# A ring of five split weight groups, and nine of sixteen weight parts split ahead of the expert stage

## The chip, the cores and the metric

The kernel runs on all 8 cores of one Trainium2 chip, four on each of its two dies. Each core works alone on one of the eight sequences for everything after the first layer; no core waits for another. A core has five engines with queues of their own: TensorE (PE, matmuls), VectorE (DVE), ScalarE (ACT), GpSimd (POOL) and SyncE (SP, here the queue that issues the transfers). They wait for each other by semaphores only. SBUF is the on-chip memory of 128 partitions, PSUM the matmul accumulators. The metric is the device time of the slowest core in microseconds (us).

## What is computed

x is (8, 375, 128). Three layers follow each other; this is the reference, cut:

```python
h = tdnn(x, W, b, gamma, beta)              # 5-tap convolution, batch norm over all 8 sequences, relu: (8, 371, 128)
h = h + mamba(layernorm(h))                 # selective scan: 256 channels, 16 states, recurrence over 371 tokens
h = h + experts(layernorm(h))

def experts(x, w1, b1, w2, b2, router_w, router_b):
    probs = softmax(x @ router_w + router_b)                 # 64 experts
    top_w, top_idx = top_k(probs, 42)
    comb = scatter(softmax(top_w), top_idx)                  # (tokens, 64)
    h = gelu(einsum('td,edh->teh', x, w1) + b1)              # every expert, hidden 256
    y = einsum('teh,ehd->ted', h, w2) + b2
    return einsum('ted,te->td', y, comb)
```

All in float32. Each core computes the convolution of all eight sequences for the batch norm's moments, and the rest for its own sequence of T = 371 tokens.

## The kernel before

Large products are made of float16 pieces: an operand is cut into a high half and a low half (the rest that the high half leaves), and a product is three matmuls, high by high, low by high and high by low.

**Weights.** The 64 experts are 8 groups of 8. Each group has two weight parts, p = 2 grp for w1 and p = 2 grp + 1 for w2, so there are 16 parts of 128 x 2048 float32 (1 MB). SP loads part p into stage[p % 3] (L301), once the part three before it has been split. A split is two instructions: `split_high` writes the float16 high half (L249 on ScalarE, L252 on VectorE), `split_low` subtracts it from the scaled original (L258, VectorE). Both go into `w_split[grp % W_RING]`, a ring of four groups; a group's slot is free when the group four before it is done on TensorE (`down_done`). Parts 0 to 2 have their high half on ScalarE in the first stage. Part 3 is on VectorE ahead of the scan. Part 4 has its high half on ScalarE and its low half on VectorE, both behind the scan (L679, L918). Parts 5 to 15 are VectorE's, inside the expert loop: a high or a low half in every second step from step 3, the last in step 45 (L1001 to L1004).

**The scan.** For each of 16 states n, ScalarE makes the decay `dA` (L671, four buffers), TensorE casts the B row into PSUM, VectorE multiplies it (L884) and scans (L903, hs), GpSimd weighs the result with the C row (L354, L357, hc), and TensorE adds hc up (L479). The last weighings are shared: VectorE makes the second half of states 13 and 14 and both of 15 (L890). Then come a product with a gate (L913), a layer norm and a projection, and `h2` on GpSimd (L363).

**The routing.** A second normalisation on VectorE (`newton`: L828, L830, L834) gives x3; TensorE makes the router's logits (L522). Then a chain of small VectorE instructions of 192 columns finds the 42 largest and the weights: x_lo (L938), qn (L943), maxima (L965), replacements (L969), six steps of a polynomial for the exponential (L955), mask and normalisation (L973 to L988). TensorE flips the result into `comb` (L575), and `spread` (L550) gives each group its factors in PSUM.

**The expert loop.** 64 steps of two blocks of 128 hidden units, eight steps to a group. `up(n)` is six matmuls into PSUM (L533, L534, L540), ScalarE's gelu makes m (L707), VectorE multiplies m by the spread weights (L997), a float16 copy m_hi is made (L713 on ScalarE; L1000 on VectorE for the first three), GpSimd makes `m_lo` = m - m_hi (L371, 61 of the 64 steps; VectorE the last ones, L1008), and `down(n)` is six more matmuls into one accumulator (L559, L560, L563). The order on TensorE is written out: eight ups ahead of the weights' arrival, then one down after each up, with ups running 13 to 6 steps ahead (`ahead_of`). m has 16 buffers, m_hi and m_lo six each. Every engine does its instructions in the order they are written.

Of the kernel before, what the change touches and what calls it, by code (L numbers as in the profile page):

```python
# [15 lines left out]
F16 = mybir.dt.float16  # L16
# [6 lines left out]
P = 128  # L23
# [68 lines left out]
W_RING = 4  # L92
# [7 lines left out]
DVE_LOWS = [STEPS - 4, STEPS - 2, STEPS - 1]  # L100
COMB_AT = 8
EARLY_PARTS = 5
# [3 lines left out]
def build(nc, x, tok_w, cols_in, mats_in, conv_rows, dt_row, rb_in, sel_in, w1, w2, out):  # L106
    with ExitStack() as kept:
# [17 lines left out]
        in_hi, in_lo = (sb(n, [P, MIX_TAPS, INNER], F16) for n in ("in_hi", "in_lo"))  # L125
        z_T = sb("z_T", [P, INNER])
        dt_T = sb("dt_T", [P, HALVES, INNER])
        diag_d = sb("diag_d", [P, HALVES, P])
        out_g, out_c, out_cc = (sb(n, [P, HALVES, DIM]) for n in ("out_g", "out_c", "out_cc"))
# [10 lines left out]
        y0, y_cen, h1, h1_bias = (sb(n, [P, T]) for n in ("y0", "y_cen", "h1", "h1_bias"))  # L140
# [930 lines left out]
```

## Time and profile before

| | us |
|---|---|
| median of 3 runs | 265.81 (265.17 to 266.44) |
| span of the profiled execution, slowest core (core 1) | 265.0 |
| spans of the eight cores | 261.3 to 265.0 |
| busy in that span: TensorE, VectorE, ScalarE, GpSimd | 235.8, 219.9, 164.0, 156.7 |
| GpSimd's m_lo (L371, 61) | 128.0 |
| VectorE's low halves (L258, 16) and high halves (L252, 12) | 49.3, 28.2 |
| ScalarE's high halves (L249, 4), 1.91 each | 7.6 |

The execution under the profiler has no other time of its own than this span, from its first instruction to its last; it lies 0.8 us under the median of the runs. A row of the timeline is: start, duration, engine, line, operation, output <- inputs, shape, and in brackets how long the engine was idle before and what ended that. A duration includes time in which an instruction was issued but could not go on. "PEclk" is the clock that TensorE was granted as a share of full speed, 2.4 GHz. A few matmul records can be missing.

### The profile page before, as it was taken

Reading aid. Unit: us, or ns where it says so; the run is one execution under the profiler, and the core shown is the slowest. Engines: PE = TensorE matmul, PEld = TensorE weight load, DVE = VectorE, ACT = ScalarE, POOL = GpSimd, SP = SyncE. Lnnn points to the kernel's source line nnn. Section 1 sums busy time; section 2 is a strip of 40 time slices with the busy share of each in tenths; the row PEclk is TensorE's granted clock in tenths of the full one; section 3 lists DMA queues with packets and bytes.
Section 4 is the critical chain, followed back from the end, with each engine's and each line's share of the span. In section 5 each row is a group of like instructions: output and inputs, shape, how many; then the busy total and the mean of one; then the engine's idle time right before and its main releaser. Section 6 shows DMA issues by size and latency. Waiting matters only on the chain.

```text
span 265.0 us, 3316 instructions; the slowest of 8 cores (261.3 to 265.0 us)
## 1 busy us (share of the span) xinstructions
PE 235.8 (89%) x1139; PEld 126.9 (48%) x1139; DVE 219.9 (83%) x263; ACT 164.0 (62%) x282; POOL 156.7 (59%) x101
## 2 busy tenths in 40 slices
PE   7939997996888889999999999998886977989994
PEld 3614543542433435455555555554543544556662
DVE  2309967899999996586999999999999999994454
ACT  4204624895444731579778677675856857698980
POOL 1000000034666730100589999999999999999971
PEclk9975888888888888888888888899999999999999
DMA  7979470022333571400004413431441300000000
GB/s 156 189 171 333 163 302 2 0 65 85 77 74 79 53 282 69 158 4 0 0 2 158 158 26 136 158 110 51 158 158 28 134 0 1 0 2 0 0 2 29
DMA packets 6818, 23.68 MB, mean 89 GB/s; under 512 B 770, under 2 KB 4242, under 8 KB 4754
## 3 DMA queue, kind: packets, MB, share of 16 engines
q1 hardware_dynamic: 6802, 23.48, 29.4%
q8 instruction: 9, 0.15, 0.2%
q14 instruction: 7, 0.06, 0.1%
HBM read 23.26 MB, written 0.21 MB: 89 GB/s over the span
## 4 chain that ended last, share of the span: by engine, by line
PE 40%; issue 28%; DVE 16%; POOL 6%; DMA 5%; ACT 2%; SPq 2%; DVEq 0%
DVE hs L903 9%; POOL m_lo L371 6%; PE pair L391 5%; DMA x_all<-x_dram 5%; PE pair L540 4%; PE pair L534 4%; PE pair L533 4%; PE ysum L563 4%; PE ysum L559 4%; PE ysum L560 4%; DVE pair L884 4%; PE pair L426 1%; PE pair L435 1%; PE ysum L479 1%; PE pair L280 1%
## 5 line engine op out<-in xcount | busy, mean ns | idle before, releaser
L371 POOL TENSOR_TENSOR m_lo<-m,m_hi 128x742 f16<-128x742 f32 x61 | 128.0, 2134 | 19.9 <-DVE m_hi L1000 17.5
L707 ACT ACTIVATE m<-pair,cols 128x371 f32<-128x371 f32 x126 | 64.9, 570 | 9.0 <-PE pair L540 7.8
L997 DVE TENSOR_TENSOR m<-m,pair 128x742 f32<-128x742 f32 x64 | 56.5, 918 | 12.7 <-ACT m L707 10.0
L713 ACT CAST m_hi<-m 128x742 f16<-128x742 f32 x61 | 49.0, 811 | 25.3 <-DVE m L997 25.3
L258 DVE SCALAR_TENSOR_TENSOR w_split<-stage,w_split 128x2048 f16<-128x2048 f32 x16 | 49.3, 3082 | 0.0
L533 PE MATMUL pair<-x_hi,w_split 128*128 128x371 f16 x126 | 42.7, 341 | 2.1 <-ACT m L707 2.1
L534 PE MATMUL pair<-x_hi,w_split 128*128 128x371 f16 x126 | 42.8, 341 | 0.0
L560 PE MATMUL ysum<-m_hi,w_split 128*128 128x371 f16 x128 | 42.6, 334 | 0.0
L559 PE MATMUL ysum<-m_hi,w_split 128*128 128x371 f16 x128 | 42.6, 335 | 0.0
L563 PE MATMUL ysum<-m_lo,w_split 128*128 128x371 f16 x128 | 32.3, 335 | 8.3 <-POOL m_lo L371 7.9
L540 PE MATMUL pair<-x_lo,w_split 128*128 128x371 f16 x126 | 32.4, 341 | 0.0
L354 POOL TENSOR_TENSOR hc<-hs,cs 128x742 f32<-128x742 f32 x13 | 21.2, 1633 | 13.5 <-DVE hs L903 13.5
L252 DVE TENSOR_SCALAR w_split<-stage 128x2048 f16<-128x2048 f32 x12 | 28.2, 2348 | 0.0
L479 PE MATMUL ysum<-hc,mats 128*128 128x371 f32 x64 | 27.2, 561 | 0.9 <-DVE hc L890 0.9
L671 ACT ACTIVATE dA<-delta,a_neg 128x370 f32<-128x370 f32 x32 | 17.3, 595 | 16.1 <-DVE hs L903 15.6
L903 DVE TENSOR_TENSOR_SCAN hs<-dA,pair 128x742 f32<-128x742 f32 x16 | 27.0, 1690 | 0.0
L563 PEld LDWEIGHTS ysum<-m_lo,w_split 128*128 128x128 f16 x128 | 11.6, 100 | 20.6 <-POOL m_lo L371 13.8
L533 PEld LDWEIGHTS pair<-x_hi,w_split 128*128 128x128 f16 x126 | 13.0, 103 | 12.4 <-ACT m L707 3.2
L479 PEld LDWEIGHTS ysum<-hc,mats 128*128 128x128 f32 x64 | 13.4, 221 | 9.5 <-issue 4.6
L540 PEld LDWEIGHTS pair<-x_lo,w_split 128*128 128x128 f16 x126 | 12.9, 103 | 9.1 <-DVE x_lo L938 0.5
L560 PEld LDWEIGHTS ysum<-m_hi,w_split 128*128 128x128 f16 x128 | 13.0, 101 | 8.5
L559 PEld LDWEIGHTS ysum<-m_hi,w_split 128*128 128x128 f16 x128 | 12.9, 101 | 8.5
(203 smaller groups left out, 260.2 us busy)
## 6 DMA issues: line engine op xcount, KB each, us to landing
stage<-w_dram SPq DMA_DIRECT2D x16, 1024.0 KB, 5.0
cs<-c_rows SPq DMA_DIRECT2D x16, 185.5 KB, 3.1
x_all<-x_dram SPq DMA_DIRECT2D x8, 187.5 KB, 10.0
mats<-mats_dram SPq DMA_DIRECT2D x1, 688.0 KB, 8.8
tap_rows<-conv_rows_dram SPq DMA_DIRECT2D x1, 384.0 KB
tw<-tok_w_dram SPq DMA_DIRECT2D x1, 320.0 KB, 2.8
sel<-sel_dram SPq DMA_DIRECT2D x1, 256.0 KB, 9.5
out_dram<-sq SPq DMA_DIRECT2D x1, 185.5 KB, 2.2
```

The source lines that it names most:

```text
L258: dve.scalar_tensor_tensor(out=w_split[grp % W_RING][:, 1, layer, :], in0=stage[p % STAGES][:], scalar=WSCALE, in1=w_split[grp % W_RING][: ...
L371: pool.tensor_tensor(m_lo[n % SPLIT_BUFS][:], m[n % BUFS][:], m_hi[n % SPLIT_BUFS][:], ALU.subtract).then_inc(signal["m_lo_made"], 1)
L533: pe.matmul(into, weights(0, 0, grp, k), x_hi[:], start=True, stop=False)
L534: pe.matmul(into, weights(1, 0, grp, k), x_hi[:], start=False, stop=False)
L540: pe.matmul(into, weights(0, 0, grp, k), x_lo[:], start=False, stop=True).then_inc(signal["up_done"], 1)
L559: pe.matmul(sum_bank[:, 0:T], weights(0, 1, grp, 2 * j + h), m_hi[n % SPLIT_BUFS][:, h, :], start=False, stop=False)
L560: pe.matmul(sum_bank[:, 0:T], weights(1, 1, grp, 2 * j + h), m_hi[n % SPLIT_BUFS][:, h, :], start=False, stop=False)
L563: last = pe.matmul(sum_bank[:, 0:T], weights(0, 1, grp, 2 * j + h), m_lo[n % SPLIT_BUFS][:, h, :], start=False, stop=(n == STEPS - 1 and h ...
L707: act.activation(m[n % BUFS][:, h, :], up_banks(n)[h][:, 0:T], ACT.Gelu, scale=-1 / (XSCALE * WSCALE), bias=col["b1"][:, k:k + 1]).then_in ...
L713: act.copy(m_hi[n % SPLIT_BUFS][:], m[n % BUFS][:]).then_inc(signal["m_hi_made"], 1)
L903: dve.tensor_tensor_scan(hs[n % SCANS][:].rearrange("p h t -> p (h t)"), dA[n % DECAYS][:].rearrange("p h t -> p (h t)"), bx[n % CASTS], 0 ...
L997: dve.tensor_tensor(m[n % BUFS][:], m[n % BUFS][:], halves_of(spread_bank[1 - grp % 2][:, 0:T]), ALU.mult).then_inc(signal["m_made"], 1)
```

## The change

`W_RING` goes from 4 to 5. Nine parts instead of five are split ahead of the expert loop: parts 4, 5 and 6 have their high half made by ScalarE between the decays of states 7, 10 and 12; parts 5 and 6 have their low half on GpSimd behind its last weighing; parts 7 and 8 are split on GpSimd alone, behind h2. For parts 5 to 8 GpSimd subtracts without scaling, so the staged weights are first scaled in place and then copied to float16, two instructions instead of one. VectorE keeps the low half of part 4 where it was. In the loop VectorE splits the seven parts 9 to 15, at steps given by a table, the last in step 36, and makes the m_lo of steps 7, 15, 23, 31, 39, 47 and 55 three steps after their turn. SP issues seven loads instead of five ahead of the C rows. To make room, tiles used only before the expert stage share their memory with it, and `pos`, `e_abs`, `chain` and `quad` lie in the scan's hs and hc tiles. The semaphores of the halves are now one for each engine. TensorE's instructions are the same in number and order.

```diff
-W_RING = 4
+W_RING = 5
...
-DVE_LOWS = [STEPS - 4, STEPS - 2, STEPS - 1]
+DVE_LOWS = [*range(7, STEPS - 8, 8), STEPS - 4, STEPS - 2, STEPS - 1]
 COMB_AT = 8
-EARLY_PARTS = 5
+EARLY_PARTS = 9
+HIGHS = {"act": [0, 1, 2, 4, 5, 6], "dve": [3, *range(9, 16)], "pool": [7, 8]}
+LOWS = {"dve": [0, 1, 2, 3, 4, *range(9, 16)], "pool": [5, 6, 7, 8]}
+SCALED_PARTS = [5, 6, 7, 8]
+LOW_LAG = 3
+LOOP_SPLITS = {5: ("high", 9), 7: ("low", 9),
+               **{at: (what, p) for p, first in ((10, 12), (11, 16), (12, 21), (13, 25), (14, 30), (15, 34))
+                  for at, what in ((first, "high"), (first + 2, "low"))}}
...
+        def scaled_high(eng, p):
+
+            staged(eng, p)
+            if eng is nc.scalar:
+                eng.activation(stage[p % STAGES][:], stage[p % STAGES][:], ACT.Copy, scale=WSCALE).then_inc(signal["scaled_made"], 1)
+            else:
+                eng.tensor_scalar(stage[p % STAGES][:], stage[p % STAGES][:], WSCALE, None, ALU.mult).then_inc(signal["scaled_made"], 1)
+            eng.wait_ge(signal["scaled_made"], SCALED_PARTS.index(p) + 1)
+            if eng is nc.scalar:
+                eng.copy(hi_part(p), stage[p % STAGES][:]).then_inc(signal["w_hi_act"], 1)
+            else:
+                eng.tensor_copy(hi_part(p), stage[p % STAGES][:]).then_inc(signal["w_hi_pool"], 1)
+
+        def scaled_low(pool, p):
+            hi_ready(pool, p)
+            pool.tensor_tensor(lo_part(p), stage[p % STAGES][:], hi_part(p), ALU.subtract).then_inc(signal["w_lo_pool"], 1)
...
-            for p in range(ahead):
+            for p in range(7):
                 load(p)
...
+            scaled_low(pool, 5)
+            scaled_low(pool, 6)
             pool.wait_ge(signal["addend_made"], 1)
             pool.wait_ge(signal["h1_bias_made"], 1)
             pool.tensor_tensor(h2[:], addend, h1_bias[:], ALU.add).then_inc(signal["h2_made"], 1)
+            for p in (7, 8):
+                scaled_high(pool, p)
+                scaled_low(pool, p)
...
             for n in range(STATES):
+                if n == 7:
+                    split_high(act, 4)
+                if n in (10, 12):
+                    scaled_high(act, 5 + (n - 10) // 2)
...
-            for p in range(4, EARLY_PARTS):
-                split_high(act, p)
...
+                if n in LOOP_SPLITS:
+                    what, p = LOOP_SPLITS[n]
+                    (split_high if what == "high" else split_low)(dve, p)
+                if n - LOW_LAG in DVE_LOWS[:-3]:
+                    low_split(n - LOW_LAG)
```

GpSimd from the weighings to the end of its work, before (y is h2's tile):

```order
L354 TENSOR_TENSOR hc<-hs,cs 128x742 x13
L357 TENSOR_TENSOR hc<-hs,cs 128x371 x2
L363 TENSOR_TENSOR y<-quad,h_bias 128x371
L371 TENSOR_TENSOR m_lo<-m,m_hi 128x742 x61
L107 UNCONDITIONAL_BRANCH
```

And now:

```order
L403 TENSOR_TENSOR hc<-hs,cs 128x742 x13
L406 TENSOR_TENSOR hc<-hs,cs 128x371 x2
L302 TENSOR_TENSOR w_split<-stage,w_split 128x2048 x2
L414 TENSOR_TENSOR y<-hc,h_bias 128x371
L293 TENSOR_SCALAR stage<-stage 128x2048
L298 CAST w_split<-stage 128x2048
L302 TENSOR_TENSOR w_split<-stage,w_split 128x2048
L293 TENSOR_SCALAR stage<-stage 128x2048
L298 CAST w_split<-stage 128x2048
L302 TENSOR_TENSOR w_split<-stage,w_split 128x2048
L425 TENSOR_TENSOR m_lo<-m,m_hi 128x742 x54
```

Two instructions of 2048 columns have come in ahead of h2 and six behind it; seven m_lo have gone.

VectorE in the expert loop from step 7, before; m is the product of a step:

```order
L252 TENSOR_SCALAR w_split<-stage 128x2048
L997 TENSOR_TENSOR m<-m,pair 128x742 x2
L258 SCALAR_TENSOR_TENSOR w_split<-stage,w_split 128x2048
L997 TENSOR_TENSOR m<-m,pair 128x742 x2
L252 TENSOR_SCALAR w_split<-stage 128x2048
L997 TENSOR_TENSOR m<-m,pair 128x742 x2
```

And now, from the low half of part 9 in step 7 to the low half of part 11 in step 18:

```order
L284 SCALAR_TENSOR_TENSOR w_split<-stage,w_split 128x2048
L1052 TENSOR_TENSOR m<-m,pair 128x742 x3
L1044 TENSOR_TENSOR m_lo<-m,m_hi 128x742
L1052 TENSOR_TENSOR m<-m,pair 128x742 x2
L280 TENSOR_SCALAR w_split<-stage 128x2048
L1052 TENSOR_TENSOR m<-m,pair 128x742 x2
L284 SCALAR_TENSOR_TENSOR w_split<-stage,w_split 128x2048
L1052 TENSOR_TENSOR m<-m,pair 128x742 x2
L280 TENSOR_SCALAR w_split<-stage 128x2048
L1052 TENSOR_TENSOR m<-m,pair 128x742 x2
L284 SCALAR_TENSOR_TENSOR w_split<-stage,w_split 128x2048
```

An m_lo has come in between, and the halves stand two or three steps apart in places of the table's choosing.

## Rows read from the trace of the kernel before

**Rows 1.** The view of the cores: the two dies.

```profile
die 0 (median of its cores): 263.5 us, clock 0.877
die 1 (median of its cores): 262.6 us, clock 0.854
```

**Rows 2.** Busy time by stretch, core 1; columns as in its first line.

```profile
core 1: us, PE busy (x) PEld busy (x) DVE busy (x) ACT busy (x) POOL busy (x), PEclk, DMA share, GB/s
139.00:172.00 33.00, 32.95 (x174) 18.53 (x172) 33.00 (x24) 23.96 (x42) 33.00 (x16) 0.81 0.37 128
...
173.00:206.00 33.00, 27.11 (x164) 15.10 (x162) 33.00 (x22) 21.93 (x39) 33.00 (x15) 1.00 0.32 110
...
232.00:262.00 30.00, 29.14 (x183) 17.73 (x183) 18.73 (x21) 24.36 (x42) 25.59 (x17) 1.00 0.00 1
```

**Rows 3.** The page, part 5: busy, mean ns of one, idle before, releaser.

```profile
L371 POOL TENSOR_TENSOR m_lo<-m,m_hi 128x742 f16<-128x742 f32 x61 | 128.0, 2134 | 19.9 <-DVE m_hi L1000 17.5
...
L671 ACT ACTIVATE dA<-delta,a_neg 128x370 f32<-128x370 f32 x32 | 17.3, 595 | 16.1 <-DVE hs L903 15.6
```

**Rows 4.** Timeline, GpSimd, 158 to 168: start, duration (us), instruction.

```profile
158.41 1.59 POOL L371 TENSOR_TENSOR m_lo<-m,m_hi 128x742 f16<-128x742 f32 x1
159.96 2.58 POOL L371 TENSOR_TENSOR m_lo<-m,m_hi 128x742 f16<-128x742 f32 x1
...
164.05 3.64 POOL L371 TENSOR_TENSOR m_lo<-m,m_hi 128x742 f16<-128x742 f32 x1
```

**Rows 5.** Timeline, VectorE: splits with GpSimd idle, and in the loop.

```profile
44.20 2.29 DVE L258 SCALAR_TENSOR_TENSOR w_split<-stage,w_split 128x2048 f16<-128x2048 f32 x1
46.40 1.22 DVE L252 TENSOR_SCALAR w_split<-stage 128x2048 f16<-128x2048 f32 x1
...
158.59 2.50 DVE L252 TENSOR_SCALAR w_split<-stage 128x2048 f16<-128x2048 f32 x1
161.00 1.75 DVE L997 TENSOR_TENSOR m<-m,pair 128x742 f32<-128x742 f32 x2
162.68 3.56 DVE L258 SCALAR_TENSOR_TENSOR w_split<-stage,w_split 128x2048 f16<-128x2048 f32 x1
```

**Rows 6.** Timeline, GpSimd and then VectorE, 52 to 54.5.

```profile
52.38 0.49 POOL L340 CAST bc<-rest 64x371 bf16<-64x371 f32 x1 [17.21 <-DVE rest L866]
52.95 1.07 POOL L342 TENSOR_TENSOR bc<-rest,bc 32x371 bf16<-32x371 f32 x1
...
52.51 0.76 DVE L858 SCALAR_TENSOR_TENSOR chain<-quad,chain 128x371 f32<-128x371 f32 x1 [0.27 <-ACT quad L653]
53.19 1.23 DVE L858 SCALAR_TENSOR_TENSOR chain<-quad,chain 128x371 f32<-128x371 f32 x1
```

**Rows 7.** Timeline at the scan's end: ScalarE, GpSimd, VectorE.

```profile
93.15 1.91 ACT L249 ACTIVATE w_split<-stage 128x2048 f16<-128x2048 f32 x1
...
93.50 0.97 POOL L357 TENSOR_TENSOR hc<-hs,cs 128x371 f32<-128x371 f32 x1 [0.79 <-DMA cs<-c_rows]
95.93 1.19 POOL L357 TENSOR_TENSOR hc<-hs,cs 128x371 f32<-128x371 f32 x1 [1.45 <-DVE hs L903]
...
97.81 1.43 DVE L890 TENSOR_TENSOR hc<-hs,cs 128x371 f32<-128x371 f32 x3
```

**Rows 8.** Timeline of SP's queue, 90 to 107, and the page, part 6.

```profile
90.68 15.62 SPq L301 DMA_DIRECT2D stage<-w_dram  x3
...
stage<-w_dram SPq DMA_DIRECT2D x16, 1024.0 KB, 5.0
```

**Rows 9.** Timeline, GpSimd, 110 to 112.

```profile
110.36 0.84 POOL L363 TENSOR_TENSOR y<-quad,h_bias 128x371 f32<-128x371 f32 x1 [13.25 <-DVE quad L929]
```

**Rows 10.** Timeline, VectorE, 112 to 118.

```profile
112.25 0.55 DVE L828 TENSOR_TENSOR first<-quad,r 128x371 f32<-128x371 f32 x1 [1.97 <-ACT r L628]
...
113.38 0.55 DVE L834 SCALAR_TENSOR_TENSOR x<-step,first 128x371 f32<-128x371 f32 x1
...
117.79 0.35 DVE L955 SCALAR_TENSOR_TENSOR ew<-ew,qn 128x192 f32<-128x192 f32 x1
```

More of the change, by code:

```diff
@@ L242, in build, with hi_part, lo_part, hi_ready @@
         PARTS = 2 * GROUPS
+        def hi_part(p):
+            return w_split[p // 2 % W_RING][:, 0, p % 2, :]
+        def lo_part(p):
+            return w_split[p // 2 % W_RING][:, 1, p % 2, :]
+        def hi_ready(eng, p):
+            by = next(e for e in HIGHS if p in HIGHS[e])
+            eng.wait_ge(signal["w_hi_" + by], HIGHS[by].index(p) + 1)
+        def lo_ready(eng, p):
+            by = next(e for e in LOWS if p in LOWS[e])
+            eng.wait_ge(signal["w_lo_" + by], LOWS[by].index(p) + 1)
@@ L255, in split_low @@
         def split_low(dve, p):
[L256 to L260 removed]
+            hi_ready(dve, p)
+            dve.scalar_tensor_tensor(out=lo_part(p), in0=stage[p % STAGES][:], scalar=WSCALE, in1=hi_part(p),
+                                     op0=ALU.mult, op1=ALU.subtract).then_inc(signal["w_lo_dve"], 1)
@@ L267, in high_ready, with low_ready @@
                 eng.wait_ge(signal["m_hi_made"], n - FIRST_HIGHS + 1)
+        def low_ready(eng, n):
+            if n in DVE_LOWS:
+                eng.wait_ge(signal["m_lo_last"], DVE_LOWS.index(n) + 1)
+            else:
+                eng.wait_ge(signal["m_lo_made"], n + 1 - sum(k < n for k in DVE_LOWS))
         def up_banks(n):
@@ L312, in _ @@
                 sp.dma_start(cs[n % CS][:], c_rows[n:n + 1, :].broadcast_to([P, T])).then_inc(c_in[n % CS], 16)
-            for p in range(ahead, PARTS):
+            for p in range(7, PARTS):
                 load(p)
@@ L702, in gelu @@
             def gelu(n):
-                after(act, signal["m_lo_made"], n - BUFS + 1)
+                if n >= BUFS:
+                    low_ready(act, n - BUFS)
                 for h in range(2):
@@ L988, in _, with low_split @@
             dve.tensor_tensor(cw[:, :, 1, :], cw[:, :, 0, :], cw_hi[:], ALU.subtract).then_inc(signal["cw_lo_made"], 1)
-            todo = [(split, p) for p in range(EARLY_PARTS, PARTS) for split in (split_high, split_low)]
+            def low_split(n):
+                high_ready(dve, n)
+                dve.wait_ge(signal["down_done"], n - SPLIT_BUFS + 1)
+                dve.tensor_tensor(m_lo[n % SPLIT_BUFS][:], m[n % BUFS][:], m_hi[n % SPLIT_BUFS][:], ALU.subtract
+                                  ).then_inc(signal["m_lo_last"], 1)
             for n in range(STEPS):
@@ L1000, in _ @@
                     dve.tensor_copy(m_hi[n % SPLIT_BUFS][:], m[n % BUFS][:]).then_inc(signal["m_hi_first"], 1)
[L1001 to L1009 removed]
+                if n in LOOP_SPLITS:
[3 more added lines that the diff above has]
+                    low_split(n - LOW_LAG)
+            for n in DVE_LOWS[-3:]:
+                low_split(n)
             dve.wait_ge(signal["h2_made"], 1)
```

105 lines of the change are left out of this document (44 added, 61 removed).

## The prediction

> **What bounds the kernel now.** I read the cores first. The slowest core, core 1, spans 265.0 us, 0.8 under the median of the runs, 265.81; sums below are made against 265.0 and 0.8 is added at the end. Die 0 has a mean granted clock of 0.877, die 1 of 0.854, yet die 1 is not the longer one [rows 1]. So the clock of the matmuls does not set the time. The busy time by stretch says the same for the expert stage: core 1 issues 174 matmuls in 33 us at a granted clock of 0.81 and 164 in the next 33 us at 1.00, while VectorE and GpSimd are busy for all 33 us of both [rows 2]. GpSimd's 61 subtractions of L371 take 128.0 us [rows 3].
>
> Two timelines show why they take 2.1 us each. Alone, one takes 1.59 us, and the next starts 1.55 us later (158.41, then 159.96). Next to a VectorE split it takes 2.58 or 3.64 [rows 4]. The splits take 1.22 and 2.29 us while GpSimd is idle, 2.50 and 3.56 in the loop [rows 5]. One engine stands still until the other's instruction ends: a high half holds GpSimd up for 1.0 us (2.58 less 1.59), a low half for 2.05. Four steps of the loop therefore cost 4 x 1.55 + 1.0 + 2.05 = 9.25 us, 2.31 a step. The reader should see an exclusive resource, whose total is the sum of both engines' uses of it.
>
> Before the expert stage the chain that ended last runs over VectorE: scans, the last weighings (97.81), the normalisations, the routing [rows 7, 10]. GpSimd is all but idle in 97 to 127. That idle time is where the change puts work.
>
> **Scan: ScalarE takes parts 4, 5 and 6.** Five ScalarE instructions of 2048 columns at 1.91 us [rows 7] = 9.6 us, against 1.91 taken from behind the scan. ScalarE idles 16.1 us ahead of the decay exponentials, and four decays may be ahead of the scan [rows 3]. An insertion of two is 3.8 us, and four periods of 2.43 us (93.50 to 95.93 [rows 7]), less the exponentials' 1.2 each, leave 4.9. I cost it at 0; without the decays made ahead it would be up to 2.6. SP's two earlier loads (parts 5 and 6) go out before the C rows; that is one megabyte of 5.0 us ending near the store of the C rows [rows 8], bounds 0 to 1, taken as 0.
>
> **Behind the scan: GpSimd's low halves 5 and 6.** They follow the last weighing on GpSimd with nothing to wait for. No row has this size. From 371 columns in 0.84 us [rows 9] and 742 in 1.59 [rows 4] a subtraction of 2048 takes 1.59 + 1306 x 0.75/371 = 4.2 us (an estimate; 4.4 in proportion to 742 columns). The first starts where the last weighing ends, 95.93 + 1.19 = 97.1. VectorE's three last weighings, due at 97.81 and done in 1.43 us [rows 7], read two tiles of SBUF, as do the instructions that wait in rows 6. The first of them waits until 101.3. Then whose turn is it? At 52.95 GpSimd's subtraction was issued while VectorE's quadratic step of 52.51 ran, and it went ahead of VectorE's next step, issued at 53.19, which took 1.23 us instead of some 0.5 [rows 6]. So they alternate: first weighing until 101.8, GpSimd's second subtraction until 106.0, then weighings two and three until 107.0. Before, they ended at 99.2. TensorE had some 0.6 us of matmuls still to catch up then, so the chain moves by **+7.2 us**. Bounds: +3.5 if VectorE's three go as one block, +8.
>
> The Trainium skill (SBUF — State Buffer, SBUF: two separate sides) calls the shared port pair an exclusive lock held for the whole instruction, where the loser fully blocks. Rows 4 to 6 agree up to 1.6 us of GpSimd work; none has a 4.2 us instruction. If the two engines shared bandwidth in proportion instead, this term would be about 1.5 us in place of 7.2.
>
> **In the routing: parts 7 and 8 on GpSimd.** h2 stands at 110.36 and takes 0.84 [rows 9]. The third late load of before, which is part 7, was issued 15.3 us after 90.68, at 106.0, and lands 5.0 us later, at 111.0 [rows 8]. All of this moves with the 7.2, so I keep the clock of before. From 111.3 GpSimd has for each part a scaling, a cast and a subtraction. The first two have one input: the cast of 371 columns took 0.49 [rows 6], so 2048 lie between 1.5 (with 0.15 us of start-up) and 2.7 (in proportion); I take 2.0. Together 2 x (2.0 + 2.0 + 4.2) = 16.4 us. VectorE's chain in the same time [rows 10]:
> The scaling holds L828 (112.25) until 113.3. The cast then holds L834 (113.38) until 115.7, so x3 ends 2.3 late, and the first expert matmuls with it. The subtraction of part 7 holds L938 until 120.4. The scaling of part 8 holds L943 until 122.9, its cast the first step of L955 until 125.2, and its subtraction the second step of L955 until 129.8. That one began at 117.79. From there on GpSimd is done and the rest of the routing runs as before: **+12.0 us** on the combine weights and on everything behind them. With 1.5 for a one-input instruction it is 10, with 2.7 it is 15. TensorE has eight up products (9.2 us) to fill this, and then waits; they were work done ahead in both kernels.
>
> After gaps of 4 to 6 us the granted clock may be 0.50 for a while, as nothing in this window shows; it costs at most some 5 us of slower matmuls on the chain, below nothing is excluded as a gap speeds nothing there. I take +1.0.
>
> **In the expert stage.** Removed from the loop: four parts, 4 x 3.05 us of GpSimd's waiting; and seven m_lo of 1.55 us go to VectorE, at the 0.84 to 0.91 of its product of the same size [rows 5]. GpSimd's total falls from 128 to 54 x 1.55 + 7 x 3.05 + 7 x 0.85 = 111 us. But TensorE is right behind. A step is 12 matmuls. From 139 to 172 the clock was 0.81 and TensorE was busy for 32.95 of 33.00 with 174 matmuls [rows 2]: at 0.81 it cannot go faster than 12 x 0.189 = 2.27 us and an eighth of a spread, 2.29. And the splits are not thinned out between steps 12 and 36: six pairs in 24 steps, as before one in four, with VectorE's own m_lo beside them and with a wait on down_done in each group's first. VectorE needs there 24 x 0.84 + 6 x 3.5 + 3 x 0.85 = 44 us plus 15 waits of about 0.8, 56 us, which is 2.3 a step too. So up to step 36 nothing is gained. The gain is that the last split stands at step 36 and not at 45. From 232 to 262 TensorE was the bound, 183 matmuls in 29.1 us, 0.159 each at 1.00 [rows 2]. The nine steps, nine downs and eight ups and a spread, are 103 matmuls: 16.4 us instead of 9 x 2.31 = 20.8. That is 4.4, and with 0.02 a step in the 33 before, 5.1; I take **-5 us**. Bounds -9 (no VectorE queueing) and 0 (VectorE late after each burst: high, low, high, low and an m_lo within six steps).
>
> Sum: 265.0 + 7.2 + 12.0 + 1.0 - 5.0 = 280.2; with 0.8, **281.0 us**.
>
> **Rivals.**
> (A) The other side, faster. A long GpSimd instruction does not keep VectorE out for its length, so the early parts are really hidden in GpSimd's idle time. Places: 97.8 and 112 to 130. Price then: the stage's -5, 260.8 us. It decides once the two delays together are under 5 us. For it: no row has a GpSimd instruction over 1.6 us alone, and GpSimd is idle there. Against it: all pairs of rows 4 to 7 fit whole-instruction blocking.
> (B) VectorE keeps the port when its instructions stand back to back. Then only one GpSimd instruction is in front of the weighings: +3.5 in place of 7.2. The routing has a semaphore wait between most instructions, so its 12 hardly changes: 277.3 us. Against it: 52.95 to 54.42 [rows 6].
> (C) TensorE's new gaps bring the granted clock to 1.00 before the loop begins. Then steps 3 to 11, with one pair only, run near 1.9 instead of 2.31: -3.5, 277.5 us. For it: core 1 went to 1.00 at about 172 while busy, with no gap [rows 2].
> (D) The clock stays at 0.81 to the end. The tail from step 36, 272 matmuls, then costs 272 x (0.189 - 0.159) = 8.2 more: 289.2 us. For it: TensorE is now less held up inside the loop. Against it: on core 1 the clock rose with TensorE 32.95 of 33.00 busy [rows 2]. The Trainium skill (TensorE: Matmul & The Clock Gate, Part 1: The HAM clock gate) says a die with three or more cores at dense matmuls is held at 13/16 of the clock while the load lasts; by that rule alone, this case would be the forecast, while the trace shows 0.81 given up under load.
>
> **How the numbers follow.** Forecast 0.60 (281), A 0.12 (261), B 0.12 (277), C 0.08 (277.5), D 0.08 (289). All the bounds together reach from 265.8 + 3.5 + 10 - 9 = 270 to 265.8 + 8 + 15 + 5 = 294, but not all will lie on one side. The range 269 to 291 leaves out A and a few per cent at the ends. What this measurement can tell from no change is about 0.5%, 1.3 us. Faster by more than that: A, 0.12. Within it: 0.02, the part of A whose delays come near 5 us. Slower: 0.86.
>
> **What the changed profile would show.** Step one: two GpSimd instructions w_split<-stage,w_split behind the last hc, over 4 us each, and VectorE's three last weighings taking some 9 us in place of 1.43. If they take under 3, A holds; about 5, B. Step two: L828, L834, x_lo, qn and two steps of ew each lengthened, the first product m 19 us later; GpSimd busy for some 17 us of 118 to 138. Step three: m_lo at 1.6, 2.6 and 3.6 us up to step 36, then 1.6 throughout; matmuls 0.159 us apart behind it. Wrong would be a first product m less than 5 us late, or an expert loop over 9 us shorter.

## The result, and the profile after

The changed kernel takes 282.06 us (median of 4 runs, 279.12 to 291.62) against 266.03 before (265.17 to 266.44): a ratio of 1.059, 95% interval 1.055 to 1.063. The longest run, 291.62, is one in which two cores of a die were granted a clock of 0.78 and took some 9 us longer than any other; here and below ratios leave such slow runs out, while medians and ranges include them. Slower, as forecast (281.0). The profiled execution took 282.69 us. Its slowest core is again core 1, with a span of 280.9 us where it was 265.0.

The view of the cores, the two dies, against [rows 1]:

```profile
die 0 (median of its cores): 277.7 us, clock 0.849
die 1 (median of its cores): 277.6 us, clock 0.836
```

The page, part 5, of after; its first line answers to the first of [rows 3]. L284 and L280 are VectorE's low and high halves of weight parts, L1044 the m_lo that VectorE took over:

```profile
L425 POOL TENSOR_TENSOR m_lo<-m,m_hi 128x742 f16<-128x742 f32 x54 | 105.8, 1972 | 27.0 <-ACT m_hi L763 17.4
...
L284 DVE SCALAR_TENSOR_TENSOR w_split<-stage,w_split 128x2048 f16<-128x2048 f32 x12 | 30.5, 2543 | 0.0
...
L1044 DVE TENSOR_TENSOR m_lo<-m,m_hi 128x742 f16<-128x742 f32 x10 | 13.5, 1357 | 10.5 <-ACT m_hi L763 10.5
...
L280 DVE TENSOR_SCALAR w_split<-stage 128x2048 f16<-128x2048 f32 x8 | 14.8, 1853 | 3.8 <-PE ysum L611 3.8
```

GpSimd's m_lo total fell from 128.0 to 105.8 us, its idle time rose from 19.9 to 27.0: GpSimd is relieved in the loop. The loss stands ahead of it. GpSimd's timeline of core 1, 92 to 152 (start, us, instruction), answers to [rows 7, 9]:

```profile
94.70 1.18 POOL L406 TENSOR_TENSOR hc<-hs,cs 128x371 f32<-128x371 f32 x1 [1.45 <-DVE hs L953]
95.85 8.37 POOL L302 TENSOR_TENSOR w_split<-stage,w_split 128x2048 f16<-128x2048 f32 x2
118.01 0.84 POOL L414 TENSOR_TENSOR y<-hc,h_bias 128x371 f32<-128x371 f32 x1 [13.79 <-DVE hc L979]
119.16 5.37 POOL L293 TENSOR_SCALAR stage<-stage 128x2048 f32<-128x2048 f32 x1 [0.31 <-DMA stage<-w_dram]
124.59 1.89 POOL L298 CAST w_split<-stage 128x2048 f16<-128x2048 f32 x1
126.57 4.24 POOL L302 TENSOR_TENSOR w_split<-stage,w_split 128x2048 f16<-128x2048 f32 x1
130.89 5.36 POOL L293 TENSOR_SCALAR stage<-stage 128x2048 f32<-128x2048 f32 x1
136.32 1.89 POOL L298 CAST w_split<-stage 128x2048 f16<-128x2048 f32 x1
138.30 4.06 POOL L302 TENSOR_TENSOR w_split<-stage,w_split 128x2048 f16<-128x2048 f32 x1
```

And VectorE's timeline of the same core, 94 to 150, answers to the last of [rows 7] and to [rows 10]:

```profile
94.97 1.70 DVE L953 TENSOR_TENSOR_SCAN hs<-dA,pair 128x742 f32<-128x742 f32 x1
96.58 8.50 DVE L940 TENSOR_TENSOR hc<-hs,cs 128x371 f32<-128x371 f32 x3
...
119.90 3.30 DVE L878 TENSOR_TENSOR first<-hc,r 128x371 f32<-128x371 f32 x1 [1.97 <-ACT r L676]
123.12 0.53 DVE L880 SCALAR_TENSOR_TENSOR step<-pair,r0sq 128x371 f32<-128x371 f32 x1
...
126.03 0.86 DVE L988 TENSOR_TENSOR x_lo<-x,x_hi 128x371 f16<-128x371 f32 x1
...
127.01 4.02 DVE L993 SCALAR_TENSOR_TENSOR qn<-ex,wrec 128x192 f32<-128x192 f32 x1
...
131.57 3.17 DVE L1005 SCALAR_TENSOR_TENSOR ew<-qn 128x192 f32<-128x192 f32 x1
...
135.25 0.34 DVE L1005 SCALAR_TENSOR_TENSOR ew<-ew,qn 128x192 f32<-128x192 f32 x1
...
136.77 1.66 DVE L1005 SCALAR_TENSOR_TENSOR ew<-ew,qn 128x192 f32<-128x192 f32 x1
...
138.75 3.82 DVE L1005 SCALAR_TENSOR_TENSOR ew<-ew,qn 128x192 f32<-128x192 f32 x1
...
148.95 0.93 DVE L1052 TENSOR_TENSOR m<-m,pair 128x742 f32<-128x742 f32 x1 [3.24 <-PE pair L598]
```

And the three weighings of 96.58 one by one (the view of the tile hc, core 1: shortest, median and longest in ns, then the starts of the first and the last):

```profile
L940 DVE TENSOR_TENSOR hc<-hs,cs x3: 532/3728/4393, 96.6 to 104.5; 128x371 f32<-128x371 f32 x3
```

The reader should lay the timelines over each other. A 0.35 us step of 192 columns takes 3.82 because it was issued at 138.75, inside the subtraction of 138.30, and ends just behind it. The three weighings take 8.50 us instead of 1.43: the first (3.73) waits for GpSimd's first subtraction, the second (4.39) for its second. Between 96 and 142 the critical work stood still, in short instructions, for most of the time in which GpSimd had long ones.

For all comparisons below, time counts from the start of the last scan (94.97 on core 1 of after): VectorE's work before it is the same, and it starts up to some 5 us apart on different cores. Microseconds from there, read from the start rows of each kernel's timeline of core 1 (step n is the start of the expert loop's n-th product m; the stage is from the first m to the final operation):

| kernel | weighings end | L878 of the last normalisation | first m | final operation | stage |
|---|---|---|---|---|---|
| before | 3.04 | 16.05 | 29.98 | 165.54 | 135.6 |
| after | 10.11 | 24.93 | 53.98 | 182.75 | 128.8 |

So the expert stage starts 24.0 us later and is 6.8 shorter; the last scan itself began 1.2 earlier on this core. 24.0 - 6.8 - 1.2 = 16.0, the difference of the spans (15.9).

TensorE by stretches of 8 us, core 1 of after; columns as in [rows 2]:

```profile
100.00:108.00 8.00, 4.82 (x8) 2.18 (x8) 6.06 (x5) 0.00 (x0) 4.22 (x1) 0.52 0.00 0
...
140.00:148.00 8.00, 2.24 (x8) 1.39 (x9) 5.47 (x14) 0.47 (x1) 2.35 (x1) 0.50 0.39 131
...
164.00:172.00 8.00, 8.00 (x44) 4.55 (x43) 3.26 (x4) 6.63 (x12) 6.15 (x5) 0.81 0.28 116
172.00:180.00 8.00, 8.00 (x51) 4.93 (x50) 6.46 (x6) 5.97 (x11) 6.45 (x3) 0.98 0.10 16
...
220.00:228.00 8.00, 5.20 (x25) 2.67 (x24) 8.00 (x6) 2.99 (x6) 7.70 (x4) 0.79 0.00 0
...
252.00:260.00 8.00, 8.00 (x52) 4.95 (x51) 4.25 (x6) 6.56 (x13) 6.49 (x5) 1.00 0.00 0
```

And three longer ones of core 5:

```profile
148.00:204.00 56.00, 56.00 (x295) 31.71 (x294) 49.82 (x43) 42.85 (x76) 47.72 (x23) 0.81 0.22 76
212.00:235.00 23.00, 23.00 (x147) 14.22 (x146) 22.67 (x20) 20.93 (x37) 22.84 (x12) 1.00 0.01 1
236.00:268.00 32.00, 32.00 (x204) 19.81 (x203) 17.06 (x20) 28.45 (x50) 24.09 (x16) 1.00 0.01 1
```

On core 5 no row leaves TensorE idle in the stage, and up to 204 VectorE and GpSimd have time left: TensorE is the bound there, and the stage takes 126.1 us although the granted clock stayed at 0.81 until about 209. On core 1 the clock was 1.00 from about 173, but TensorE waited 2.7 us at 187.5 and 2.8 us in 220 to 228, the second time behind the burst of splits before step 36 and with the clock dropping behind it; 128.8 us. Over the eight cores the stage takes 125.1 to 128.9 us, where it took 135.5 or 135.6 on each of them before; the shortest are cores 4 and 5, those with the longest stretch at 0.81. Why they are the shortest no run here shows.

### The profile page after: what moved, and what is told of

The parts are those of the page before. It is cut to its first block, busy times and chain, and to the rows that moved or that the text cites. A ratio compares the mean times of both kernels' runs of the same rounds, so it can differ in the third digit from the quotient of the medians.

```text
span 280.9 us, 3318 instructions; the slowest of 8 cores (272.8 to 280.9 us)
## 1 busy us (share of the span) xinstructions
PE 239.4 (85%) x1139; PEld 130.6 (46%) x1139; DVE 219.4 (78%) x262; ACT 171.6 (61%) x286; POOL 165.6 (59%) x102
## 4 chain that ended last, share of the span: by engine, by line
DVE 41%; PE 38%; issue 11%; DMA 4%; SPq 2%; ACT 2%; DVEq 0%
DVE hs L953 7%; DVE w_split L284 6%; DVE m L1052 5%; PE ysum L611 5%; PE ysum L607 5%; PE ysum L608 5%; PE pair L587 4%; PE pair L588 4%; PE pair L594 4%; DMA x_all<-x_dram 4%; DVE w_split L280 4%; DVE pair L934 4%; DVE m_lo L1044 2%; DVE hc L940 2%; DVE qn L993 1%
## 5 line engine op out<-in xcount | busy, mean ns | idle before, releaser
L425 POOL TENSOR_TENSOR m_lo<-m,m_hi 128x742 f16<-128x742 f32 x54 | 105.8, 1972 | 27.0 <-ACT m_hi L763 17.4
L1052 DVE TENSOR_TENSOR m<-m,pair 128x742 f32<-128x742 f32 x64 | 56.3, 920 | 14.3 <-ACT m L757 9.1
L608 PE MATMUL ysum<-m_hi,w_split 128*128 128x371 f16 x128 | 42.0, 329 | 0.0
L607 PE MATMUL ysum<-m_hi,w_split 128*128 128x371 f16 x128 | 42.0, 330 | 0.0
L533 PE MATMUL ysum<-hc,mats 128*128 128x371 f32 x64 | 30.0, 605 | 7.0 <-DVE hc L940 7.0
L284 DVE SCALAR_TENSOR_TENSOR w_split<-stage,w_split 128x2048 f16<-128x2048 f32 x12 | 30.5, 2543 | 0.0
L533 PEld LDWEIGHTS ysum<-hc,mats 128*128 128x128 f32 x64 | 14.2, 236 | 16.9 <-DVE hc L940 9.5
L1044 DVE TENSOR_TENSOR m_lo<-m,m_hi 128x742 f16<-128x742 f32 x10 | 13.5, 1357 | 10.5 <-ACT m_hi L763 10.5
L611 PEld LDWEIGHTS ysum<-m_lo,w_split 128*128 128x128 f16 x128 | 12.2, 99 | 17.0 <-DVE m_lo L1044 6.7
L587 PEld LDWEIGHTS pair<-x_hi,w_split 128*128 128x128 f16 x126 | 13.3, 106 | 9.7 <-issue 1.6
L280 DVE TENSOR_SCALAR w_split<-stage 128x2048 f16<-128x2048 f32 x8 | 14.8, 1853 | 3.8 <-PE ysum L611 3.8
L588 PEld LDWEIGHTS pair<-x_hi,w_split 128*128 128x128 f16 x126 | 13.1, 104 | 8.6 <-issue 1.1
## 6 DMA issues: line engine op xcount, KB each, us to landing
x_all<-x_dram SPq DMA_DIRECT2D x8, 187.5 KB, 8.6
```

The lines of the kernel that those rows point to most:

```text
L284: dve.scalar_tensor_tensor(out=lo_part(p), in0=stage[p % STAGES][:], scalar=WSCALE, in1=hi_part(p), op0=ALU.mult, op1=ALU.subtract).then_i ...
L425: pool.tensor_tensor(m_lo[n % SPLIT_BUFS][:], m[n % BUFS][:], m_hi[n % SPLIT_BUFS][:], ALU.subtract).then_inc(signal["m_lo_made"], 1)
L587: pe.matmul(into, weights(0, 0, grp, k), x_hi[:], start=True, stop=False)
L588: pe.matmul(into, weights(1, 0, grp, k), x_hi[:], start=False, stop=False)
L607: pe.matmul(sum_bank[:, 0:T], weights(0, 1, grp, 2 * j + h), m_hi[n % SPLIT_BUFS][:, h, :], start=False, stop=False)
L608: pe.matmul(sum_bank[:, 0:T], weights(1, 1, grp, 2 * j + h), m_hi[n % SPLIT_BUFS][:, h, :], start=False, stop=False)
```

## The experiments

**Theory.** GpSimd's long instructions, put where VectorE's short ones are the critical chain, stop that chain for their length. **Rivals.** The price comes from being in the way at all (hand-overs, a colder clock), not from the length; or the ring, the order of the loads and ScalarE's insertions cost it; or GpSimd in its idle time is free and the loop got worse.

Four kernels came first, each from the changed kernel. In `x1_after_weigh` GpSimd waits for VectorE's last weighings before low halves 5 and 6:

```
+            pool.wait_ge(signal["last_weighed"], len(DVE_WEIGHS))
             scaled_low(pool, 5)
             scaled_low(pool, 6)
```

> GpSimd waits for VectorE's four last weighings (last_weighed) before its low halves 5 and 6; nothing else differs from the changed kernel. Theory (a GpSimd instruction that reads SBUF keeps VectorE's two-tile instructions out for its whole length, and the two take turns): the three last weighings take 1.4 us instead of 8.5 and end 3.0 us after the last scan's start instead of 10.1. But the two GpSimd instructions, then about 3 to 11.5 us behind it, now meet VectorE's low half of part 4, which waits some 4 us. Of the 8.1 us by which the third normalisation is late, 3 to 4 stay. Total 277 us, from 282. Rival (the lateness comes from the other edits ahead of the expert stage, ScalarE's insertions, the earlier loads or the shared tiles): the weighings stay long or the total stays at 282.

Measured: 272.63 us (272.24 to 273.13), 1.033 of before (1.028 to 1.039) where the changed kernel has 1.059: 2.6 points, 7 us. VectorE's timeline of core 1, and GpSimd's:

```profile
94.91 1.42 DVE L941 TENSOR_TENSOR hc<-hs,cs 128x371 f32<-128x371 f32 x3
...
100.16 2.48 DVE L284 SCALAR_TENSOR_TENSOR w_split<-stage,w_split 128x2048 f16<-128x2048 f32 x1
...
104.29 2.68 DVE L885 SCALAR_TENSOR_TENSOR hc<-step,first 128x371 f32<-128x371 f32 x1
```

```profile
96.41 10.15 POOL L302 TENSOR_TENSOR w_split<-stage,w_split 128x2048 f16<-128x2048 f32 x2 [2.20 <-DVE hc L941]
```

One added wait gives 7 us of weighings back. The same two subtractions stand 2.2 us later. The first falls where VectorE waits for TensorE and ScalarE anyway; VectorE's own low half of part 4 goes ahead of the second, and is only 0.2 us longer than alone (2.48 against 2.29 [rows 5]); the second then holds up one step (2.68 in place of 0.55). So the two cost some 2 us there (the last normalisation starts at 17.1, against 14.9 in `x3_no_pool` below) and not the 3 to 4 expected, and the kernel is 4 us faster than forecast. The first m comes 7.8 us earlier than in the changed kernel (46.2 against 54.0).

`x2_no_78` takes parts 7 and 8 off GpSimd and gives them to VectorE's loop, a half at every second step from 3 to 37:

```
-            for p in (7, 8):
-                scaled_high(pool, p)
-                scaled_low(pool, p)
```

> Parts 7 and 8 are split by VectorE in the expert loop again: halves of parts 7 to 15 in every second step from 3 to 37. GpSimd keeps the low halves of parts 5 and 6 behind its last weighing. Theory: the routing's instructions are as short as in the kernel before, so the first product m comes 38 to 39 us after the last scan's start instead of 53 to 55; four more halves in the loop cost 3 to 4 us of the expert stage. Total 271 us. Rival (the routing is late because TensorE runs at a lower clock there and not because of the port): the first product comes at 50 or later.

Measured: 268.09 us (266.80 to 272.07), 1.014 (1.002 to 1.026). The first m comes at 36.8 us, where 38 to 39 were expected and the rival of the colder clock wanted 50 or more. Parts 7 and 8 on GpSimd therefore cost 12 us net (4.5 points), though they shorten the loop by four splits.

`x3_no_pool` has no weight split on GpSimd at all (ring of five, the loads, ScalarE's highs 4 to 6 and VectorE's m_lo all stay; without GpSimd's subtraction parts 5 and 6 need no scaling, so ScalarE has three insertions and not five):

```
-            scaled_low(pool, 5)
-            scaled_low(pool, 6)
...
-            for p in (7, 8):
-                scaled_high(pool, p)
-                scaled_low(pool, p)
...
+LOOP_SPLITS = {3: ("low", 5), 5: ("low", 6),
+               **{7 + 2 * i: (what, p) for i, (p, what) in enumerate(...)}}
```

> GpSimd splits nothing. ScalarE keeps the high halves of 4, 5 and 6 in the scan (without the scaled copy), VectorE makes the low halves of 5 and 6 in steps 3 and 5 and parts 7 to 15 from step 7 to 41. Ring of five, VectorE's seven m_lo, the shared tiles and the early loads stay. Theory: with GpSimd's long instructions gone the stages ahead of the expert loop are as before (first product m 30 us after the last scan's start), and the loop is 2 us shorter than before, since the splits end at step 41 instead of 45 but VectorE has the m_lo too: 264 us. Rival (something else in the change is slow): 270 or more.

Measured: 262.04 us (259.90 to 264.43), 0.987 (0.982 to 0.993), and on another chip, as `x11_no_pool_again`, 260.82 us, 0.986 (0.982 to 0.990).

> The kernel without weight splits on GpSimd once more, on the chip of these runs. It took 0.987 of the kernel before on one chip, where the kernel without VectorE's seven m_lo took 0.999 on another. If the difference of 1.2% is the m_lo, the ratio is 0.987 again (263); if it is the chip's granted clock, it is 0.993 or more.

The ratio is 0.987 again, which that text puts down to the m_lo. But this chip granted 0.97 to 0.99 as the first one had, so the run does not separate the m_lo from the clock; `x5_last_lows` below comes back to this.

So everything else in the change together gains 1.3%, and the splits on GpSimd turn that into a loss of 5.9%. The rival that the ring, the loads or the insertions cost the time is out; all five insertions are in `x6_one_and_one`, which takes 0.974. ScalarE's insertions show nothing in the scan; its timeline in after, core 1:

```profile
73.81 1.90 ACT L291 ACTIVATE stage<-stage 128x2048 f32<-128x2048 f32 x1
75.74 1.90 ACT L296 CAST w_split<-stage 128x2048 f16<-128x2048 f32 x1
77.54 2.08 ACT L723 ACTIVATE dA<-delta,a_neg 128x370 f32<-128x370 f32 x4
```

`x4_memset` asks whether it is GpSimd's being busy or its reading. Two memsets of 4096 columns (extra work into a free buffer) stand in place of the two subtractions, and these follow behind cw_lo, the last instruction of the routing:

```
-            scaled_low(pool, 5)
-            scaled_low(pool, 6)
+            for at in range(2):
+                pool.memset(w_split[4][:, at, :, :], 0.0)...
...
+            pool.wait_ge(signal["cw_lo_made"], 1)
+            scaled_low(pool, 5)
+            scaled_low(pool, 6)
```

> In the place of its low halves 5 and 6 behind the last weighing GpSimd fills the free ring slot with zeros twice, 4096 float16 columns each, some 3 to 5 us an instruction: it is as busy but reads nothing. The two low halves come behind the routing (cw_lo made), ahead of parts 7 and 8, so the first m_lo are late and the total means little; it is looked at for the weighings alone. Theory (what keeps VectorE out is the second read path that GpSimd uses): the weighings take 1.4 to 2 us. Rival (any long GpSimd instruction that touches SBUF keeps VectorE out): they take 6 us or more.

Measured: 279.8 us in its one run. GpSimd's and VectorE's timelines, core 1:

```profile
92.67 6.96 POOL L411 MEMSET w_split<- 128x4096 f16 x2
```

```profile
93.44 1.42 DVE L943 TENSOR_TENSOR hc<-hs,cs 128x371 f32<-128x371 f32 x3
```

For 7 us GpSimd writes, and VectorE's two-input weighings beside it take 1.42 us, as with GpSimd idle (1.43). It is not GpSimd's work as such that blocks. The whole kernel is no faster, since here all of GpSimd's splits lie between the combine weights and the first m_lo, where step 12 is reached at 73.6 us, as late as in the changed kernel (73.9).

**The size of an instruction.** `x7_no_scaling` is the changed kernel without the scaling of parts 7 and 8 (their high halves are not scaled):

```
-                eng.tensor_scalar(stage[...], stage[...], WSCALE, None, ALU.mult)...
```

> The changed kernel without the scaling of parts 7 and 8 on GpSimd (the two instructions of 5.37 us are left out, so the high halves of these parts are not scaled); cast and subtraction stay. If each GpSimd instruction costs the routing its full length, the first product m comes 10.7 us earlier than in the changed kernel and the time is about 271.5 us. If the cost comes from being in the way at all (one hand-over for each instruction, or the colder clock after the gaps), it comes under 5 us earlier, 277 or more.

Measured: 273.7 us (272.74 to 275.30), 1.030 (1.022 to 1.037), 2.9 points or 7.8 us under the changed kernel. GpSimd's timeline, core 1:

```profile
115.43 1.89 POOL L293 CAST w_split<-stage 128x2048 f16<-128x2048 f32 x1
117.40 4.24 POOL L303 TENSOR_TENSOR w_split<-stage,w_split 128x2048 f16<-128x2048 f32 x1
```

The first m comes at 45.4 us instead of 54.0, on cores 0, 5 and 7 at 46.6, 45.9 and 45.7 instead of 53.0, 53.2 and 53.1; on all eight cores it is 6.4 to 9.1 us earlier. The rival of hand-overs wanted under 5. But it is not the 10.7 of the two rows either. The timelines of after say why. VectorE was free again at 134.7 (its `ew` of 131.57 ended, and a full-speed one stands at 135.25), while the scaling of 130.89 lasted until 136.25. On all eight cores the instruction that waited for a scaling ended 3.8 to 4.0 us after the scaling's start. Less its own 0.34 to 0.55, the scaling keeps VectorE out for some 3.5 of its 5.37 us, and two of them for at most 7.0. What lets VectorE in before the scaling's recorded end is not shown.

**What the expert stage is bound by.** `x5_last_lows` is x3 with VectorE's seven m_lo given back to GpSimd, `x8_act_in_loop` is x3 with the high halves of parts 7 to 15 on ScalarE, and with VectorE's splits ending in step 34 instead of 41:

```
 x5: -DVE_LOWS = [*range(7, STEPS - 8, 8), STEPS - 4, STEPS - 2, STEPS - 1]
     +DVE_LOWS = [STEPS - 4, STEPS - 2, STEPS - 1]
 x8: +ACT_SPLITS = {n - 3: p for n, (_, p) in LOOP_SPLITS.items() if p > 6}
     +        if split in ACT_SPLITS:                     (in ScalarE's loop, behind m_hi)
     +            split_high(act, ACT_SPLITS[split])
```

> This is the kernel in which GpSimd splits no weights (262.0 us), with VectorE's seven m_lo of steps 7 to 47 given back to GpSimd. If the subtractions on VectorE shorten the stage because both engines share one resource (7 x 0.7 us less of it), this kernel is some 3 to 5 us slower, 266. If TensorE or VectorE's own queue is right behind up to step 36, as the prediction argues, it is within 1 us of 262.

> The kernel without weight splits on GpSimd, and the nine high halves of parts 7 to 15 made by ScalarE in the expert loop instead of VectorE, the low halves by VectorE at steps 8 to 34. ScalarE has about 9 of 33 us idle there and does not hold GpSimd up. If the loop is bound by what VectorE and GpSimd share, nine high halves of about 1.2 us each come off, up to 11 us, until TensorE binds: 254 to 257. If VectorE's splits are hidden there anyway, or ScalarE's gelu and m_hi become late by 1.9 us each, no gain: 261 to 264.

Measured: x5 266.06 us, 0.999 (0.996 to 1.003); x8 259.38 us (258.82 to 259.70), 0.975 (0.969 to 0.980). x8 lies between its two forecasts (254 to 257 and 261 to 264): 1.2 points below x3, with a stage of 127.8 us in place of 133.2. So VectorE's high halves, or their later end in step 41, had a price in the loop, if a smaller one than the theory allows; the two are not separated. TensorE is then busy for 136.4 of the 141 us from 110 on, on core 1 at a granted clock of 0.92; on core 2, at 1.00, it is busy for 126.6 of them and the stage takes 127.4. What looks like TensorE at its limit is in good part its clock. In x5 the clock is in the way too: its ratio is 1.2 points above x3's, but its profiled execution had a granted clock of 0.875 and x3's of 0.977. In the trace 1.6 us of the difference lie ahead of the first m (29.98 against 28.34), where the two kernels are alike, so they are the clock's; the stage is 135.1 against 133.2 us, and at two clocks of one kernel (cores 1 and 5 of x6) it differs by 0.4. At most 1.5 us are left for the m_lo.

**Where GpSimd may split.** `x6_one_and_one` is x2 with low half 5 behind the last weighings and low half 6 behind cw_lo:

```
+            pool.wait_ge(signal["last_weighed"], len(DVE_WEIGHS))
             scaled_low(pool, 5)
...
+            pool.wait_ge(signal["cw_lo_made"], 1)
             scaled_low(pool, 6)
```

> GpSimd takes the low half of part 5 only when VectorE's last weighings are done, and that of part 6 only behind cw_lo, both where VectorE has little to do; nothing else is on GpSimd. Theory (whole-instruction blocking, price only where VectorE has work on the path): last weighings 1.42 us, first product m up to 2 us later than without GpSimd, the loop two low halves shorter, about 260 to 262 us. If a 4.2 us subtraction costs its length wherever it stands, 266 or more.

Measured: 258.95 us (258.79 to 260.04), 0.974 (0.969 to 0.979). GpSimd's timeline, core 1:

```profile
97.60 4.07 POOL L300 TENSOR_TENSOR w_split<-stage,w_split 128x2048 f16<-128x2048 f32 x1 [2.21 <-DVE hc L937]
...
120.67 4.08 POOL L300 TENSOR_TENSOR w_split<-stage,w_split 128x2048 f16<-128x2048 f32 x1 [12.12 <-DVE cw L1035]
125.23 1.60 POOL L422 TENSOR_TENSOR m_lo<-m,m_hi 128x742 f16<-128x742 f32 x1 [0.48 <-DVE m_hi L1052]
```

The same 4.1 us instruction costs nothing at these two places: the first m stands at 28.35 us, as without it (28.34). The stage is 129.9 us against 133.2 of x3, with two low halves fewer in the loop. The price of a long GpSimd instruction is set by its place.

**Both together.** `x9_both` is x6 with x8's high halves on ScalarE, `x10_both_last_lows` the same without VectorE's seven m_lo.

> Low half 5 on GpSimd behind the last weighings, low half 6 behind cw_lo, and the high halves of parts 7 to 15 on ScalarE in the loop: both changes that each gave about 2.6% against the kernel before. If VectorE and GpSimd's shared resource still binds, their gains add: another 2 to 4 us, 255 to 257. If TensorE binds once one of them is made (136.4 of 141 us busy in the expert stage with ScalarE's high halves), it ends where each of them did, 258.5 to 259.5.

> The kernel x9_both with VectorE's seven m_lo of steps 7 to 47 given back to GpSimd. If TensorE binds the stage, no difference to x9_both (within 0.5%). If the shared resource binds, it is 2 to 4 us slower.

Measured: x9 256.03 us (253.31 to 258.86), 0.964 (0.957 to 0.971); x10 254.44 us (252.25 to 262.48), 0.957 (0.951 to 0.962). Most of the gains add: from x3's 133.2 the stage falls by 3.3 us in x6, by 5.4 in x8 and by 7.5 in x9. In x8 TensorE was not yet the limit that the other expectation had it to be. Both are faster than either kernel of this case; whether x10 beats x9 their intervals don't separate, but x10 is not the 2 to 4 us slower that a bound by VectorE and GpSimd would have made it: VectorE's m_lo gain nothing here. Busy time of core 1, x10 and then x3; columns as in [rows 2]:

```profile
145.00:170.00 25.00, 21.19 (x129) 11.82 (x127) 22.29 (x16) 25.00 (x39) 23.94 (x12) 1.00 0.46 165
170.00:195.00 25.00, 22.98 (x144) 13.67 (x143) 17.30 (x14) 23.65 (x36) 24.47 (x14) 1.00 0.09 38
195.00:220.00 25.00, 24.54 (x157) 14.98 (x154) 15.69 (x19) 21.93 (x40) 23.72 (x15) 1.00 0.01 2
```

```profile
145.00:170.00 25.00, 22.16 (x138) 12.91 (x136) 25.00 (x19) 17.76 (x32) 24.70 (x10) 1.00 0.26 89
170.00:195.00 25.00, 21.08 (x127) 11.76 (x126) 25.00 (x19) 18.39 (x32) 24.40 (x11) 1.00 0.37 127
195.00:220.00 25.00, 20.40 (x126) 11.71 (x124) 25.00 (x21) 18.02 (x31) 24.70 (x12) 1.00 0.00 1
```

With the high halves gone VectorE is no longer full (17.30 of 25.00 against 25.00) and TensorE does more in the later stretches; in the first of them ScalarE is now the full one, 25.00 of 25.00.

All kernels in one table; the last three columns as in the table further up, core 1:

| kernel | time, us | ratio to before | weighings end | first m | stage |
|---|---|---|---|---|---|
| before | 266.03 | 1 | 3.04 | 29.98 | 135.6 |
| after | 282.06 | 1.059 | 10.11 | 53.98 | 128.8 |
| x1: lows 5, 6 behind the weighings | 272.63 | 1.033 | 3.03 | 46.22 | 127.9 |
| x2: parts 7, 8 off GpSimd | 268.09 | 1.014 | 10.09 | 36.76 | 129.1 |
| x7: scaling left out | 273.7 | 1.030 | 10.1 | 45.37 | 126.5 |
| x3: no split on GpSimd | 262.04 | 0.987 | 3.03 | 28.34 | 133.2 |
| x5: x3 with m_lo back on GpSimd | 266.06 | 0.999 | 3.03 | 29.98 | 135.1 |
| x8: x3 with highs on ScalarE | 259.38 | 0.975 | 3.03 | 29.97 | 127.8 |
| x6: one low half at each of two idle places | 258.95 | 0.974 | 3.04 | 28.35 | 129.9 |
| x9: both | 256.03 | 0.964 | 3.03 | 28.36 | 125.7 |
| x10: both, m_lo back on GpSimd | 254.44 | 0.957 | 3.04 | 28.35 | 125.1 |

The 1.6 us between a first m at 28.35 and one at 29.98 are the clock's (a mean of 0.97 to 0.99 against 0.88 on core 1; in x6 both values stand side by side, on different cores), so times are compared by their ratios, each to runs of the kernel before on the same chip.

## Why the prediction was right, and where it was off

The forecast of 281.0 stands 1.1 us under the 282.06 measured, and the mechanism is the one forecast. That closeness is partly luck: the part ahead of the stage was 3.8 us too small, the gain in the stage 1.8 too small, and core 1's scan began 1.2 earlier.

- **Scan insertions, loads: 0.** Right. ScalarE's pair of 3.8 us stands at 73.81, and the last scan starts no later than before (94.97, 1.2 earlier on this core).
- **Scan end: +7.2.** Measured 8.50 - 1.43 = 7.07, with one weighing behind the first subtraction (3.73 us) and two behind the second (4.39 and 0.53). Rival B (VectorE in one block, 5 us) and rival A (under 3) are out. The subtraction of 2048 columns takes 4.06 to 4.24 us, estimated 4.2.
- **Routing: +12.0.** The step that failed is the size "I take 2.0" for a one-input GpSimd instruction. The cast took 1.89, but the scaling 5.37, twice the upper bound of 2.7: a cast of another size was the only row, and scaling in place, f32 to f32, is not a cast. The whole work was 22.8 us and not 16.4. What VectorE lost by row: 2.75 (L878), 0.32 (x_lo), 3.66 (qn), 2.83, 1.31 and 3.47 (ew), each against its length of before, 14.3 us in sum. It is not 6.4 more than forecast but 2.3, inside the bounds of 10 to 15, because a scaling lets VectorE in after 3.5 us, and because VectorE's small instructions of up to 0.47 us ran in that gap.
- **Colder clock: +1.0.** Too small. From the weighings' end to L878 the chain took 14.8 us in place of 13.0, with TensorE's mean clock at 0.52 in 100 to 108; and 0.8 of the 15.1 us that were added between L878 and the first m is not in the six rows. That is 2.6 together, inside the 0 to 5; that all of it is the clock's is not shown.
- **Expert stage: -5.0.** -6.8 on core 1, -9.5 on core 5 (126.1 against 135.6), inside the bounds for one and past the lower bound of -9 for the other, as also on core 4 (-10.5). "An expert loop over 9 us shorter" was one of the prediction's own signs of being wrong, and two of the eight cores show it. What failed is "up to step 36 nothing is gained". From step 12 to step 36 VectorE took 55.9 us (55.5 before), near the 56 that I worked out. But the first 12 steps, with one pair of splits, took 19.9 us instead of 25.6, at a clock of 0.50 until 151.8 and of 0.81 from there. I counted TensorE as the limit there; VectorE ran ahead of it. That lead was then used up later, when TensorE would have waited as it had done before (27.11 of 33.00 busy in [rows 2]). At step 42 the loop was 12.5 us ahead (83.0 against 95.5 from the first m), and then TensorE set the pace with 52 matmuls in 8 us, and 5.7 were lost again.
- **Rival C** (1.00 earlier in the loop). The clock did reach 1.00 at step 12 on core 1, where it had been step 21 before, but at the same time in the kernel (172.9 us, 172.5 before): it is the loop that began later. And the stage was shorter on core 5, which had 0.81 until 209. So it gained nothing that shows. **Rival D** (0.81 to the end) did not come about: 52 matmuls in 8 us at 1.00 from 228 on. The Trainium skill (TensorE: Matmul & The Clock Gate, Part 1: The HAM clock gate) would have a die with three or more cores at dense matmuls held at 13/16 as long as the load lasts. The trace does not agree: core 5 had TensorE 56.00 of 56.00 us busy at 0.81, and then went to 1.00 under the same load.
- **The working.** "Slower: 0.86" does not follow from the chances of the cases: all but A's 0.12 are slower, which is 0.88; the 0.02 within the noise is a part of A and was counted twice. And VectorE's m_lo took 1.36 us each on average (L1044), not the 0.85 that the stage's sum has for them.

On the port itself, the Trainium skill (SBUF — State Buffer, SBUF: two separate sides) calls it an exclusive lock for the whole instruction; a VectorE operation with two SBUF inputs meets it only against a GpSimd operation that reads SBUF. The casts and subtractions here agree to 0.2 us, x4's memset (1.42 us of weighings beside it) agrees with the exception, and the scaling (3.5 of 5.37 us) does not agree: there the measurement decides.

Left open: how much VectorE's seven m_lo are worth (at most 1.5 us in x3, nothing in x10), why the same kernel got a clock near 0.98 on some cores and chips and 0.87 on others, and why the changed kernel's stage was shortest on cores 4 and 5.

## What to carry to other kernels

An engine's idle time is free only where the engine it shares a resource with is idle too, or works on nothing critical. Here 4.1 us of GpSimd's subtraction cost nothing behind a semaphore that says VectorE's burst is over, and its full length 2 us earlier. When work is moved ahead of a loop, list what the shared partner has to do there, and price the longest single instruction, since that is what a short one waits for. And take the price of an instruction only from a row of its own kind: operation, input and output type.

## What the runs showed of the hardware that was not expected

- GpSimd on 2048 columns of 128 partitions: cast f32 to f16 1.89 us, subtraction of f16 from f32 4.06 to 4.24, multiplication by a constant in place, f32 to f32, 5.37. ScalarE does the same multiplication in 1.90.
- A multiplication of 5.37 us kept VectorE's two-input instructions out for only about 3.5 us, in all 16 places on the eight cores; casts and subtractions kept them out to within 0.2 us of their end.
- Write-only work of GpSimd (6.96 us of memset) did not slow VectorE's two-input weighings beside it (1.42 us for three, 1.43 with GpSimd idle).
- After TensorE's gaps the granted clock was 0.50 to 0.52 for stretches of several us (100 to 108, 140 to 148), where the kernel before had 0.81 throughout; I put some 2.6 us down to it, an estimate from what the instruction rows leave over.
- Cores with a clock near 0.98 in the whole kernel reach the first m 1.6 us earlier than those with 0.87 (28.35 against 29.98 in x6), and x6's stage takes only 0.4 to 0.7 less: with VectorE and GpSimd busy nearly all the time up to the last split, that stage hardly asks for the clock.
